# Squares of gelu's output and their additions, moved to VectorE

## The diff under test

The squares become products of h with itself on VectorE. VectorE also makes all additions of the four tiles, for every chunk, in one function `squares`, and one semaphore, `sq_summed`, counts finished chunks. In the first stage `squares` of chunks 0 and 1 stand before and behind the low part of chunk 3, those of chunks 2 and 3 behind it. In the second stage chunk 0 stands between the normalisation and the low part of chunk 2, chunk 1 between those of chunk 3, and chunks 2 and 3 behind them. ScalarE's gelu of a chunk now waits for `sq_summed` of two chunks earlier. The declarations of semaphores are left out below.

```diff
...
 
             def sum_h(k, r):
                 n = CHUNKS * k + r
-                if r == CHUNKS - 1:
-                    pe.wait_ge(last_sq_summed, k + 1)
-                else:
-                    pe.wait_ge(gstep, 3 * ((CHUNKS - 1) * k + r + 1))
+                pe.wait_ge(sq_summed, n + 1)
                 if k == 1 and r == 0:
                     pe.wait_ge(normed, ALL_NORMED)
                 for t in range(TPC):
...
                     act.wait_ge(up_done, FT * n + f + 1)
                     if r >= 2:
                         act.wait_ge(down_done, n - 1)
-                        act.wait_ge(sq_done, FT * (n - 2) + f + 1)
+                        act.wait_ge(sq_summed, n - 1)
                     elif k == 1 and f == 0:
                         act.wait_ge(pv_done, ALL_UNITS)
                         act.wait_ge(summed, ALL_UNITS)
                     act.activation(h[:, r % 2, f, :], UP(k, r, f), ACT.Gelu).then_inc(gelu_done, 1)
-
-            def squares(k, r):
-                n = CHUNKS * k + r
-                for f in range(FT):
-                    act.wait_ge(gelu_done, FT * n + f + 1)
-                    if f == 0 and r >= 2:
-                        act.wait_ge(ss_done, n - 1)
-                    elif f == 0 and k == 1:
-                        act.wait_ge(*((exp_done, ALL_UNITS) if r == 0 else (side_done, last_job("den", 0))))
-                    act.activation(hsq[r % 2][:, f, :], h[:, r % 2, f, :], ACT.Square).then_inc(sq_done, 1)
 
             def store_y(k, r):
                 act.wait_ge(down_done, CHUNKS * k + r + 1)
...
                 gelus(0, r)
                 if r > 0:
                     store_y(0, r - 1)
-                squares(0, r)
                 if r + 2 < CHUNKS:
                     high_part(0, r + 2)
             store_y(0, CHUNKS - 1)
...
             normalise_first(1)
             gelus(1, 0)
             high_part(1, 1)
-            squares(1, 0)
             gelus(1, 1)
             roots(7, 2, slice(0, 2 * TPC))
-            squares(1, 1)
             store_y(1, 0)
             high_part(1, 2)
             gelus(1, 2)
             high_part(1, 3)
             store_y(1, 1)
-            squares(1, 2)
             gelus(1, 3)
             store_y(1, 2)
-            squares(1, 3)
             store_y(1, 3)
             roots(8, 1, slice(0, TILES))
 
...
             pool.wait_ge(dn_step, 2)
             pool.tensor_tensor(w, w, tern_neg[:, 1, :], ALU.subtract).then_inc(tern_dn_ready, 1)
 
-            def sum_squares(k):
-                for r in range(CHUNKS - 1):
-                    n = (CHUNKS - 1) * k + r
-                    sq = hsq[r % 2]
-                    pool.wait_ge(sq_done, FT * (CHUNKS * k + r + 1))
-                    pool.tensor_tensor(sq[:, 0, :], sq[:, 0, :], sq[:, 1, :], ALU.add).then_inc(gstep, 1)
-                    pool.tensor_tensor(sq[:, 2, :], sq[:, 2, :], sq[:, 3, :], ALU.add).then_inc(gstep, 1)
-                    pool.wait_ge(gstep, 3 * n + 2)
-                    pool.tensor_tensor(sq[:, 0, :], sq[:, 0, :], sq[:, 2, :], ALU.add).then_inc(gstep, 1)
-
             def mask(pair, u):
 
                 c, jt, off = UNITS_OF[u]
...
                 total = psums[:, rank[c] % 2, :, :]
                 pool.tensor_tensor(total, total, probs[:, u % PBUF, :, :], ALU.add).then_inc(summed, 1)
 
-            sum_squares(0)
             pool.wait_ge(y_turned, CHUNKS)
             pool.memset(yT[:, :], 0.0).then_inc(yT_cleared, 1)
             def slot(pair, u):
...
                     slot(p + s // UNITS, s % UNITS)
             for s in range(ROT, UNITS):
                 slot(PAIRS - 1, s)
-            sum_squares(1)
 
 
         @block.vector
...
                 dve.tensor_tensor(xl[:, r % 2, :], TURN_BANK, xh[:, r % 2, :].bitcast(F32),
                                   ALU.subtract).then_inc(xl_ready, 1)
 
-            def sum_last_squares(k):
-
-                n = CHUNKS * k + CHUNKS - 1
-                sq = hsq[1]
-                dve.wait_ge(sq_done, FT * n + 2)
+            def squares(k, r):
+
+                n = CHUNKS * k + r
+                sq = hsq[r % 2]
+
+                def square(f):
+                    dve.wait_ge(gelu_done, FT * n + f + 1)
+                    return dve.tensor_tensor(sq[:, f, :], h[:, r % 2, f, :], h[:, r % 2, f, :], ALU.mult)
+
+                if r >= 2:
+                    dve.wait_ge(ss_done, n - 1)
+                elif k == 1:
+                    dve.wait_ge(*((exp_done, ALL_UNITS) if r == 0 else (side_done, last_job("den", 0))))
+                square(0)
+                square(1)
+                step(square(2))
                 dve.tensor_tensor(sq[:, 0, :], sq[:, 0, :], sq[:, 1, :], ALU.add)
-                dve.wait_ge(sq_done, FT * n + 4)
+                step(square(3))
                 step(dve.tensor_tensor(sq[:, 2, :], sq[:, 2, :], sq[:, 3, :], ALU.add))
-                dve.tensor_tensor(sq[:, 0, :], sq[:, 0, :], sq[:, 2, :], ALU.add).then_inc(last_sq_summed, 1)
+                dve.tensor_tensor(sq[:, 0, :], sq[:, 0, :], sq[:, 2, :], ALU.add).then_inc(sq_summed, 1)
 
             def down_scale(k, n_root):
 
...
             normalise(0, 2)
             low_part(0, 2)
             normalise(0, 3)
+            squares(0, 0)
             low_part(0, 3)
+            squares(0, 1)
 
             def attention_scale(r):
 
...
                 take(i, 0, FIRST_JOBS[i], 0, chain_before(FIRST_JOBS, i), first=True)
 
 
-            sum_last_squares(0)
+            squares(0, 2)
+            squares(0, 3)
             first_take(WT_JOB)
             down_scale(0, 1)
             for r in range(CHUNKS):
...
             ask_roots(early, True)
             norm_scale(7, early, True)
             normalise(1, 2)
+            squares(1, 0)
             low_part(1, 2)
             normalise(1, 3)
+            squares(1, 1)
             low_part(1, 3)
-            sum_last_squares(1)
+            squares(1, 2)
+            squares(1, 3)
             down_scale(1, 8)
             for r in range(CHUNKS):
                 update(1, r)
```

More of the change, by code:

```diff
@@ L159, in bass_macaron_block @@
         vstep = sem("vstep")
-        last_sq_summed = sem("last_sq_summed")
-        gstep = sem("gstep")
         abs_summed = sem("abs_summed")
@@ L175, in bass_macaron_block @@
         gelu_done = sem("gelu_done")
-        sq_done = sem("sq_done")
+        sq_summed = sem("sq_summed")
         down_done = sem("down_done")
```

## What the kernel has to compute

```python
def _ternary_linear(x, w):
    alpha = jnp.mean(jnp.abs(w))
    w_t = jnp.sign(w) * (jnp.abs(w) > 0.5 * alpha).astype(w.dtype)
    rms = jnp.sqrt(jnp.sum(x * x, axis=-1, keepdims=True)) / jnp.sqrt(d)
    return jnp.einsum('bsd,fd->bsf', x / (rms + EPS), w_t)   # the value; EPS = 1e-8
def ffn(x):
    h = jax.nn.gelu(_ternary_linear(x, w_up), approximate=False)   # 128 -> 512
    return _ternary_linear(h, w_down)                              # 512 -> 128
x = x + 0.5 * ffn(_layernorm(x))
x = x + attention(_layernorm(x))     # 16 heads of 64; 50 * tanh(score / 50) before the softmax
x = x + 0.5 * ffn(_layernorm(x))
```

## Baseline

| what | value |
|---|---|
| median of three runs | 742.39 us |
| profiled execution, its time | 744.27 us |
| profiled execution, its span | 742.5 us |
| PE (TensorE) busy | 702.3 us, 95% |
| ACT (ScalarE) busy | 596.1 us, 80% |
| DVE (VectorE) busy | 550.1 us, 74% |
| POOL (GpSimd) busy | 265.5 us, 36% |
| chain that ended last | PE 87%, DVE 8%, ACT 2% |

### Profiler output for the unedited kernel

How to read it: one execution, slowest core, us unless ns; L and a number is a source line. 1 busy time by engine, 2 the same in 40 slices (tenths; PEclk the granted TensorE clock), 3 DMA queues, 4 the chain that set the end, 5 groups by cost and what they waited for, 6 DMA issues and landing times.

```text
span 742.5 us, 13925 instructions
## 1 busy us (share of the span) xinstructions
PE 702.3 (95%) x4554; PEld 351.8 (47%) x4554; DVE 550.1 (74%) x847; ACT 596.1 (80%) x678; POOL 265.5 (36%) x207
## 2 busy tenths in 40 slices
PE   2978999999999999999999999999999999999786
PEld 1643545454455444544444544545454454444354
DVE  5356677896789587977787878867895789678853
ACT  3857978888877988798879887988788987999574
POOL 3421224325242434324342343243425242345142
PEclk9997999999999999999999999999999999999999
DMA  3000000000000000000000000000000000000002
GB/s 99 0 12 1 1 5 12 1 2 1 14 0 0 0 14 0 0 0 9 6 0 0 4 11 0 0 4 11 0 0 0 4 0 0 0 1 1 0 1 57
DMA packets 9524, 4.98 MB, mean 7 GB/s; under 512 B 672, under 2 KB 9376, under 8 KB 9504
## 3 DMA queue, kind: packets, MB, share of 16 engines
q1 hardware_dynamic: 8832, 4.20, 2.1%
q10 hardware_dynamic: 672, 0.52, 0.2%
HBM read 3.67 MB, written 1.05 MB: 6 GB/s over the span
## 4 chain that ended last, share of the span: by engine, by line
PE 87%; DVE 8%; ACT 2%; issue 1%; DMA 1%; POOL 0%; DVEq 0%; SPq 0%; ACTq 0%; POOLq 0%
PE psum L446 31%; PE psum L427 29%; PE psum L375 9%; PE psum L381 4%; PE psum L406 4%; PE psum L401 4%; PE psum L315 3%; DVE psums L985 2%; DVE stats L809 1%; DVE X L875 1%; DMA X<-in_L_attn_x_dram 1%; PE psum L304 1%; PE psum L291 1%; PE psum L305 1%; DVE xn L839 1%
## 5 line engine op out<-in xcount | busy, mean ns | idle before, releaser
L649 ACT ACTIVATE clamped<-psum 128x1024 f32<-128x1024 f32 (+1 forms) x320 | 274.3, 888 | 85.6 <-PE psum L427 85.4
L985 DVE TENSOR_TENSOR psums<-psums,probs 128x1024 f32<-128x1024 f32 (+3 forms) x240 | 256.6, 1069 | 65.9 <-POOL psums L775 53.6
L446 PE MATMUL psum<-probs,V 128*64 128x512 f32 (+3 forms) x1280 | 263.0, 532 | 0.0
L427 PE MATMUL psum<-Qs,K 64*128 64x512 f32 (+3 forms) x1920 | 236.3, 378 | 0.4 <-ACT clamped L649 0.4
L427 PEld LDWEIGHTS psum<-Qs,K 64*128 64x128 f32 x1920 | 158.7, 184 | 133.3 <-issue 58.1
L775 POOL TENSOR_TENSOR psums<-psums,probs 128x1024 f32<-128x1024 f32 x48 | 114.3, 2381 | 282.9 <-DVE psums L985 282.9
L669 ACT ACTIVATE probs<-clamped 128x2048 f32<-128x2048 f32 x96 | 184.0, 1916 | 8.5 <-ACT clamped L649 1.3
L768 POOL TENSOR_TENSOR probs<-probs,causal 128x256 f32<-128x256 f32 x128 | 121.0, 951 | 119.7 <-ACT probs L660 118.7
L446 PEld LDWEIGHTS psum<-probs,V 128*64 128x64 f32 x1280 | 87.0, 137 | 140.8 <-issue 129.4
L660 ACT ACTIVATE probs<-clamped 128x1024 f32<-128x1024 f32 (+3 forms) x128 | 93.9, 734 | 0.0
L375 PE MATMUL psum<-xaT,WT 128*64 128x512 f32 x256 | 70.8, 635 | 1.0 <-DVE xaT L945 1.0
(11 more groups left out here) (100 smaller groups left out, 427.6 us busy)
## 6 DMA issues: line engine op xcount, KB each, us to landing
X<-in_L_attn_x_dram SPq DMA_DIRECT2D x4, 256.0 KB, 5.5
out_dram<-X SPq DMA_DIRECT2D x4, 256.0 KB, 2.4
raw_qkv<-in_L_attn_Wq_dram SPq DMA_DIRECT2D x8, 64.0 KB, 1.8
raw_qkv<-in_L_attn_Wk_dram SPq DMA_DIRECT2D x8, 64.0 KB, 1.9
raw_qkv<-in_L_attn_Wv_dram SPq DMA_DIRECT2D x8, 64.0 KB, 2.0
raw_o<-in_L_attn_Wo_dram SPq DMA_DIRECT2D x8, 64.0 KB, 1.9
w_up_nat<-in_L_ffn_w_up_dram ACTq DMA_DIRECT2D x1, 256.0 KB, 4.2
w_dn_nat<-in_L_ffn_w_down_dram ACTq DMA_DIRECT2D x1, 256.0 KB, 5.0
```

The lines of the kernel that those rows point to most:

```text
L427: last = pe.matmul(S(slot)[:, a, off:CH], K1[rows, kp, P * jt:P * (jt + 1)], Qs[rows, qp, CH * c + off:CH * (c + 1)], start=(n == 0), stop ...
L446: last = pe.matmul(o, V[:, jt, DH * a:DH * (a + 1)], probs[:, u % PBUF, a, off:CH], start=first, stop=last_one)
L649: act.activation(clamped[:, u % CBUF, :, off:CH], S(u % 2)[:, :, off:CH], ACT.Tanh, scale=SCALE / SOFTCLAMP).then_inc(clamp_done, 1)
L985: dve.tensor_tensor(total, total, new, ALU.add).then_inc(summed, 1)
```

## Forecast, written ahead of the run

The prediction took one chain through TensorE, across both feed-forward stages, to bound the kernel where the change acts. Head -0.95, tail +2.9 and clock +0.1 made about +2.1 us on 742.4: 744.5 us, range 742.7 to 746.2.

## Measured

The edit hardly moved the run time (+0.23%).

With the change the kernel took 744.68 us (median of 20 runs), the kernel before beside it 743.73 us: ratio 1.0023, 95% interval 1.0014 to 1.0032, slower by 0.23%.

What follows compares the result with a forecast made beforehand.

Steps and rivals of the forecast that it cites:

- The first stage gains: First feed-forward stage: 1.28 us of TensorE idle time goes, about 0.3 us is lost at the end, so about 0.95 us gained.
- GpSimd's additions stretch VectorE's normalisation of chunk 3: First stage: additions of 1.27 us each stretch it to 3.15 us, 1.12 undisturbed; TensorE idles 1.29 us for it.
- The delay by the last chunk's squares: End of first stage: seven operations on chunk 3, about 4.75 us, end some 0.3 us after the last down product and neighbouring sum.
- taking ScalarE's squares away would buy little by itself: Both feed-forward stages: ScalarE's squares lie mostly beside the chain through TensorE, so removing them gains little; no size given.
- the shorter request for roots: Second stage: it loses its stretched 1.29 us instruction, so normalisation of chunk 2 ends about 0.8 us sooner.
- The wait before up of chunk 2: Second stage: VectorE's squares of chunk 0, 4.6 us, delay the low part of chunk 2, so TensorE's up product starts 2.4 us later.
- The clock: Second stage: TensorE's clock may take a little longer to come back after the longer pause, 0.1 us.
- The end: Very end of second stage: the last sums wait for the seven operations on chunk 3, 0.5 us more.
- The way in which it would have been not slower: VectorE's operations follow at little over 0.6 us, last chunk's hidden: head gains 1.28 us, tail loses 1.9, time 743.0 us.
- the place of the squares: Second stage: VectorE squares chunk 0 before the low part of chunk 2, putting that part at 716.4 in place of 713.98.

## Looking back

### Why the prediction was right

The prediction was 744.5 us, slower by about 2.1 us; measured were 744.68 us and a ratio of 1.0023 (1.0014 to 1.0032), which on 742.4 us is 1.0 to 2.4 us. The path and the direction were right. That the time was met within 0.2 us is partly luck: the forecast started from 742.39 us, the median of three runs, while the median of the 20 beside the change was 743.73, from where +2.1 us would have given 745.8; and the errors of the terms, below, nearly cancel (+2.26 us by the stretches against +2.05 by the terms of the sum). The largest chance, 0.48, stood on slower by over 0.3%; the 0.23% lies within 0.3%, which had 0.45.

The main cause is that in the second feed-forward stage VectorE now squares and adds chunk 0 (seven operations, 4.59 us) on the path that TensorE waits on. Ahead of the low part of chunk 2 they let up of chunk 2 begin 11.20 us after up of chunk 1 in place of 8.95. With those squares and additions alone put back on ScalarE and GpSimd, that became 8.84 us, the stretch from up of chunk 1 to the last request for roots went from 32.22 to 29.19 us (28.77 before), and the kernel took 741.57 us against 742.41 before.

- **The first stage gains, said to be about 0.95 us: it gained 1.19.** The step was that GpSimd's additions stretch VectorE's normalisation of chunk 3, and TensorE idles 1.29 us for it. After, the four instructions took 1.11 us in place of 3.15 and the idle time was gone. With the change in the first stage alone, the stretch from its first down product to its request for roots was 22.14 us against 23.34 before, and the kernel took 741.2 us against 742.41. Mis-sized was the gain, put at 1.28 us: the products behind that normalisation began 1.51 us sooner. The delay by the last chunk's squares was put at 0.3 us and measured 0.30 (the last sums began 1.11 us after those ahead of them, in place of 0.81).
- **That taking ScalarE's squares away would buy little by itself is not borne out for the first stage.** ScalarE's squares of chunk 0 stood ahead of the high part of chunk 2, and so the normalisation of chunk 3 began 1.68 us behind the first down product before, and 0.38 us ahead of it after. An estimate from these numbers: unstretched, but begun as late as before, it would end 1.68 + 1.11 = 2.79 us after the first down product; stretched as before, but begun as early as after, 3.15 - 0.38 = 2.77 us after it. TensorE took up the transposes 27.73 - 24.29 = 3.44 us after it, so either would have been enough to end the wait. The first stage's gain is measured; which of the two brought it is not, since every run that took GpSimd's additions from this stage took ScalarE's squares too.
- **Beside GpSimd's additions some VectorE instructions took a GpSimd instruction's time.** The 128x8 instruction before the roots took 1.29 us beside a 1.27 us addition and 0.17 us after the change, and a second one behind it, which the prediction left out, 1.06 and 0.17. Not all are held: the four statistics instructions took 0.87 us together beside an addition of 1.30 us (706.66 us before) and 0.87 us without it (703.18 after). The Trainium skill, "SBUF — State Buffer", section "Who interferes with whom", says that VectorE in a two-port mode and GpSimd take a shared pair of ports in turns, for a whole instruction each. The trace agrees in the duration of 1.29 us; which mode the instruction ran in no run here shows. The 0.8 us that the shorter request for roots was to win for the normalisation of chunk 2 came: it began 5.57 us after up of chunk 1 before (711.39 - 705.82) and 4.80 after (707.15 - 702.35). The two instructions save 2.01 us, but then ScalarE's table load of 1.28 us, ahead of its roots, ends last, and VectorE waits 1.59 us for the roots.
- **The wait before up of chunk 2 was put at 2.4 us: it measured 2.25.** The sum of seven operations was 4.6 us and measured 712.77 - 708.18 = 4.59.
- **The clock was put at 0.1 us: it cost 0.64.** This is the term that was mis-sized most. Behind the longer pause the clock was at the lower level from the first up product on, where before the first two still followed each other by 0.31 and 0.33 us: from the first up product to the transposes of chunk 3 it took 3.55 us against 3.21. The transposes and the start of the down product lost the rest (0.85 against 0.74 us, and 3.62 against 3.43 from there to the sums); mean granted clock 0.70 against 0.77 in the stretch behind the pause. With 18 unused products keeping TensorE busy in the pause the clock stayed at 1.00, and the stretch to the sums of chunk 0 took 5.80 us in place of 8.02; up of chunk 2 still began 11.20 us after up of chunk 1. The Trainium skill, "TensorE: Matmul & The Clock Gate", section "HAM oscillation — how this bites in real kernels", says that a wait between blocks of products can drop the clock and that the price is paid again at each such wait. The trace agrees: products of 128x512 began every 0.43 us behind the pause and every 0.23 us elsewhere.
- **The end was put at 0.5 us: it measured 0.56.** The squares of the last chunk wait for the sums of chunk 1 to free their buffer, and TensorE idles 0.39 us ahead of the last sums for them; these begin 733.48 - 732.13 = 1.35 us after the sums ahead of them, in place of 0.81.
- **The way in which it would have been not slower didn't come about.** Its own sum, 743.0 us, is 0.6 us above 742.4, so it meant "not clearly slower". It needed VectorE's operations to follow each other at little over 0.6 us and the last chunk's to be hidden. Three squares in a row did take 1.89 us, but operations behind a wait for the one ahead began about 0.72 us after it, and neither stage hid its last chunk whole.

The prediction spoke of the place of the squares, ahead of the low part, and that is only half of it. With the low part of chunk 2 and the normalisation of chunk 3 moved ahead of them, up of chunk 2 began 8.08 us after up of chunk 1 in place of 11.20, but the whole stretch was 32.61 us and the kernel took 745.78 us against 742.41: the fourteen operations of chunks 0 and 1 then stood on VectorE in front of the low part of chunk 3, behind a wait of 1.36 us for the high part of chunk 2, and TensorE idled 2.42 us ahead of up of chunk 3. Gelu of chunk 2, which reuses the buffer of h of chunk 0 and waits for its squares to be summed, would have held up the same step until about 0.6 us earlier. With TensorE's clock held by unused products in that order the stretch was still 31.04 us, longer than 29.97 with the clock held in the order of the change. In both orders tried the squares stood in front of a low part that TensorE waited for; taking those of chunk 0 off VectorE brought back 3.03 of the 3.45 us that this stage lost.

Left open: other orders, such as the squares of chunk 1 behind the low part of chunk 3; more buffers for h; and a gelu that waits only for the squares. `sq_summed` counts the additions too, which don't read h: in the moved order the last square of chunk 0 ended at 714.59 us and its last addition at 716.05, so gelu waited some 1.5 us longer than its buffer asked for. None of these was tried.

### What to carry to other kernels

Before moving work to the engine with the lower busy share, list what that engine does for the bottleneck in the same stage and who waits for the buffers that the moved work reads and writes: here VectorE at 74% of the span was dearer than ScalarE at 80%, since 4.59 us of squares stood in front of one 0.68 us subtraction. Putting such work elsewhere in the same queue helps only if the next step behind it isn't waited for as well: the one other order tried moved the wait to the following chunk. A change that helps one stage and hurts another can be split by stage: the first stage alone was worth 1.2 us.

### What the runs showed that was not expected

- 18 products of no use, put on TensorE in the pause ahead of up of chunk 2 of the second stage, made the kernel after quicker, from a ratio of 1.0023 to the kernel before to 0.9994 (0.9982 to 1.0005): the stretch of the second stage fell from 32.22 to 29.97 us, since the up products behind the pause then ran at 2.4 GHz in place of 1.2. The kernel before pays most of this too (7.38 us where the held clock gave 5.80), after two short pauses of 1.22 and 1.55 us with 0.66 us of transposes between them:

```profile
712.57 0.66 PE L291 MATMUL psum<-ident,xn 128*128 128x128 f32 x4 [1.22 <-DVE xn L839]
...
714.77 0.47 PE L304 MATMUL psum<-K,w_up_t 128*128 128x512 f32 x1 [1.55 <-ACT K L554]
```

- Where the clock rises again differs between executions of one code: in the first stage 8 up products at the lower level in one execution, 8 and the transposes and more in another, 0.68 us apart at the first down product, and in the profile before some 2 us in code that the change doesn't touch. What decides it was not tested.
